# Attention of a macaron block unrolled by batch, with work reordered around each batch's matrix

### What does this kernel compute?

```
x = x + 0.5 * ffn(layernorm(x), router_w, wg, wu, wd)      # 8 experts, top 2, capacity 1.25
x = x + attn(layernorm(x), Wq, bq, Wk, bk, Wv, bv, Wo, bo)
x = x + 0.5 * ffn(layernorm(x), router_w, wg, wu, wd)      # the same weights
# attn, x is (4, 2048, 256), 16 heads of 16:
q = softmax(split_heads(x @ Wq + bq), axis=-1) * s
k = softmax(q, axis=-2) * s                                # over the 2048 rows
v = split_heads(x @ Wv + bv)
ctx = einsum('bhnd,bhne->bhde', k, v)                      # 16 x 16 for each head
out = merge_heads(einsum('bhnd,bhde->bhne', q, ctx)) @ Wo + bo
```

### Which lines change?

The loop over batches 1 and 2 is written out. At a batch's last step TensorE computes the outputs' second bank behind the keys instead of before them, and VectorE adds it in the next step, ahead of the masking. In the step with the chain, ScalarE normalizes the rows of the group after next before the matrix's high half, so GpSimd takes that group's powers first. VectorE inverts the sums of the keys after the masking, takes the reciprocals of the query sums before it waits for the matrix's maximum, and takes the first bank's head maximum of the next group while it waits for the matrix's high half. TensorE places the broadcast of the maximum between two halves of the queries. ScalarE rounds the queries' high half before it copies the products out.

```diff
-        def batches(eng, body):
-
-            body(-1, range(QUADS))
-            body(0, range(QUADS))
-            with eng.Fori(0, B - 2) as i:
-                body(i + 1, range(QUADS))
+        def batches(body):
+
+            for b in range(-1, B - 1):
+                body(b, range(QUADS))
             body(B - 1, range(QUADS - 1))
...
+                    elif j == 0 and in_batches(b - 1):
+                        if far:
+                            power(*far)
+                        norm_low(*ahead)
                     elif ahead:
                         norm_low(*ahead)
-                    if far and not (ahead and opens(*ahead)):
+                    if far and not (ahead and opens(*ahead)) and not (j == 0 and in_batches(b - 1)):
                         power(*far)
...
-                    _, ahead, _, now, _, _ = quads(b, j)
+                    far, ahead, _, now, _, _ = quads(b, j)
                     first = now and opens(*now)
                     if now and not first:
                         queries_exp(*now)
                     if isinstance(b, int) and b == B - 1 and j == QUADS - 2:
                         ffn_high(sems[1], 0)
+                    chain = j == 0 and in_batches(b - 1)
+                    if ahead and not (j == 1 and in_batches(b - 1)):
+                        norm_x(*ahead)
                     if ahead:
-                        norm_x(*ahead)
                         norm_hi(*ahead)
                     if first:
                         queries_exp(*now)
-                    if j == 0 and in_batches(b - 1):
+                    if chain and far:
+                        norm_x(*far)
+                    if chain:
                         m2_hi(b - 1)
                     if now:
                         keys_exp(*now)
+                        queries_hi(*now)
                     if j == QUADS - 1 and in_batches(b):
                         products_out(b)
-                    if now:
-                        queries_hi(*now)
...
-            def finish(b, j):
+            def finish(b, j, banks=(0, 1)):
 
                 q = QUADS * b + j
-                for k in range(2):
+                for k in banks:
...
+            def head_max(b, j, k):
+
+                dve.wait_ge(at.q, 2 * (QUADS * b + j) + k + 1)
+                ch.mark(dve.tensor_reduce(qmax[:, k * 2 * H:(k + 1) * 2 * H], by_head(bank[2 + k][:, :]), AX.X, ALU.max))
+
+            def center(b, j, banks=(0, 1)):
 
                 q, q3 = QUADS * b + j, heads_of(j)
                 part = [slice(k * 2 * H, (k + 1) * 2 * H) for k in range(2)]
-                for k in range(2):
-                    dve.wait_ge(at.q, 2 * q + k + 1)
-                    ch.mark(dve.tensor_reduce(qmax[:, part[k]], by_head(bank[2 + k][:, :]), AX.X, ALU.max))
+                for k in banks:
+                    head_max(b, j, k)
                 ch.wait()
...
+            def invert_sums():
+                ch.mark(dve.reciprocal(qsum, qsum))
+
             def soften(b, j):
 
                 q3 = heads_of(j)
-                ch.step(dve.reciprocal(qsum, qsum))
+                ch.wait()
                 dve.scalar_tensor_tensor(q3, q3, HS * QTOP, bc(qsum, 2, DH), mult, mult).then_inc(at.qs, 1)
...
             def m2_sums(m):
                 dve.wait_ge(at.gt, QUADS * (m + 1))
-                ch.step(dve.reciprocal(zr[:, :], bank[5][:, 0:KD]))
-                ch.mark(dve.tensor_scalar(zr[:, :], zr[:, :], HS, None, mult))
+                ch.step(dve.tensor_scalar(zr[:, :], bank[5][:, 0:KD], 1.0 / HS, None, mult))
+                ch.mark(dve.reciprocal(zr[:, :], zr[:, :]))
 
             def body(b, steps):
                 for j in steps:
-                    far, _, _, now, _, done = quads(b, j)
+                    far, _, turned, now, _, done = quads(b, j)
                     m = b - 1 if in_batches(b - 1) else None
                     chain = m is not None and j == 0
                     last = isinstance(b, int) and b == B - 1
...
                     if first:
                         stats(*far)
                     if now:
-                        center(*now)
+                        center(*now, (1,) if m is not None and j == 1 else (0, 1))
                     if last and j == QUADS - 2:
                         first_norm(ch_b, parts_b)
-                    if chain:
-                        m2_sums(m)
                     if far and not first:
                         stats(*far)
                     if chain:
+                        if in_batches(b - 2):
+                            finish(b - 2, QUADS - 1, (1,))
                         m2_ctx(m)
+                        m2_sums(m)
                     if done and j == 1:
                         finish(done[0], 0)
                     if now:
                         sum_heads(*now)
                     if chain:
                         m2_out(m)
+                    if now:
+                        invert_sums()
+                    if chain:
                         m2_top(m)
                     if now:
                         soften(*now)
                     if chain:
                         m2_scale(m)
+                        head_max(*turned, 0)
                         m2_lo(m)
                     if last and j == QUADS - 3:
                         dve.wait_ge(at.lo, made(B * QUADS))
                         first_stats(ch_b, parts_b)
                     if done and j:
-                        finish(*done)
-
-            def looped(b, steps):
-                if isinstance(b, int):
-                    body(b, steps)
-                else:
-                    ch.enter(b - 1, LOOP_STEPS)
-                    body(b, steps)
-                    ch.leave(B - 2)
+                        finish(*done, (0,) if j == QUADS - 1 else (0, 1))
...
-            def queries(b, j, k):
+            def queries(b, j, k, halves=(0, 1)):
                 q = QUADS * b + j
                 wait_for(pe, at.cent, q)
-                if opens(b, j) and k == 0:
+                if halves[0] == 1:
+                    pass
+                elif opens(b, j) and k == 0:
                     pe.wait_ge(at.lo, 1)
                     spin(bank[4], wq16[:, 0].rearrange("p k d -> p (k d)"), 7)
                     pe.wait_ge(xt_first, 16)
                 elif k == 0 or opens(b, j):
                     pe.wait_ge(xt_in[j % 2], turned_by((b, j)))
-                for t in range(2):
+                for t in halves:
                     for n, (a, w) in enumerate(HALVES):
                         for d in range(KD):
                             i = pe.matmul(bank[2 + k][:, t * D:(t + 1) * D], at_xt[j % 2][:, 2 * k + t, a * KD + d, :],
                                           wq16[:, w, d, :], start=(n == 0 and d == 0), stop=False)
                     i = pe.matmul(bank[2 + k][:, t * D:(t + 1) * D], bq_one[:, :], bq16[:, :], start=False, stop=True)
-                i.then_inc(at.q, 1)
+                if halves[-1] == 1:
+                    i.then_inc(at.q, 1)
 
             def keys(b, j):
 
...
                                           stop=(j == QUADS - 1 and t == G4 - 1 and m == KD - 1 and a == 1))
                 i.then_inc(at.gt, 1)
 
-            def finish(b, j):
+            def finish(b, j, banks=(0, 1)):
                 q = QUADS * b + j
                 if j == 0:
                     pe.wait_ge(at.m_lo, b + 1)
-                pe.wait_ge(qt_in[j % 2], turned_by((b, j)))
-                for k in range(2):
+                if banks[0] == 0:
+                    pe.wait_ge(qt_in[j % 2], turned_by((b, j)))
+                for k in banks:
                     if j:
                         pe.wait_ge(at.x2, 2 * q + k - 1 + 2)
                     for t in range(2):
...
             def body(b, steps):
                 for j in steps:
                     _, _, turned, _, past, done = quads(b, j)
-                    if j == 0 and in_batches(b - 1):
+                    chain = j == 0 and in_batches(b - 1)
+                    if chain:
                         m2_out(b - 1)
                     if done and j:
-                        finish(done[0], j if j > 1 else 0)
+                        finish(done[0], j if j > 1 else 0, (0,) if j == QUADS - 1 else (0, 1))
                     if turned:
                         queries(*turned, 0)
-                    if j == 0 and in_batches(b - 1):
+                    if chain:
                         m2_turn(b - 1)
-                    if turned:
+                        queries(*turned, 1, (0,))
+                        m2_spread(b - 1)
+                        queries(*turned, 1, (1,))
+                    elif turned:
                         queries(*turned, 1)
-                    if j == 0 and in_batches(b - 1):
-                        m2_spread(b - 1)
                     if done and j == 1:
                         finish(*done)
                     if past:
                         keys(*past)
```

(23 more changed lines are left out.)

### What did one profiled run look like?

The page is one execution under the profiler, slowest core; times in us unless marked ns, Lnnn a source line. Parts: engine busy times, 40 slices in busy tenths (PEclk is TensorE's granted clock), DMA queues, the critical chain, the costliest instruction groups (busy, mean ns, idle before and its releaser), DMA issues.

```text
span 1743.4 us, 36162 instructions
## 1 busy us (share of the span) xinstructions
PE 1586.5 (91%) x12981; PEld 1100.1 (63%) x12981; DVE 1114.6 (64%) x2380; ACT 844.6 (48%) x1372; POOL 749.3 (43%) x627
## 2 busy tenths in 40 slices
PE   5659999999999999977899866999999999999997
PEld 4535758485766667565787754474848575666756
DVE  8988484767676675526888887646555555546451
ACT  5645344354444444526775664444444444444352
POOL 7513524343443425036776642343334344342503
PEclk9999999999999999987999855999999999999999
DMA  8764616253443525037776551452525343342402
GB/s 271 254 172 124 132 47 122 67 125 61 107 77 91 93 75 93 4 70 187 158 158 149 182 176 30 121 119 66 114 59 111 67 97 73 90 83 81 86 7 31
DMA packets 277626, 184.31 MB, mean 106 GB/s; under 512 B 176426, under 2 KB 264244, under 8 KB 277556
## 3 DMA queue, kind: packets, MB, share of 16 engines
q1 hardware_dynamic: 246836, 140.76, 29.9%
q0 software_dynamic: 30720, 42.62, 15.4%
HBM read 91.04 MB, written 55.06 MB: 84 GB/s over the span
## 4 chain that ended last, share of the span: by engine, by line
PE 77%; DVE 9%; ACT 4%; issue 3%; another core or an unknown queue 3%; POOL 2%; DMA 2%; DVEq 0%; SPq 0%; ACTq 0%; POOLq 0%
PE bank L1777 44%; PE bank L1789 23%; PE bank L1833 1%; ACT xt L811 1%; PE bank L1724 1%; PE bank L1756 1%; DMA w_u<-rows 1%; PE bank L1667 1%; PE bank L1845 1%; DVE unit_buf L1388 1%; PE bank L1865 1%; POOL rows L563 1%; DVE xn L1119 1%; DVE xn L1266 1%
## 5 line engine op out<-in xcount | busy, mean ns | idle before, releaser
L1388 DVE SCALAR_TENSOR_TENSOR unit_buf<-bank,sc_cur,xn 128x512 f32<-128x512 f32 (+1 forms) x384 | 253.4, 660 | 400.9 <-PE bank L1777 320.1
L1777 PE MATMUL bank<-xT,w_u 128*128 128x512 f16 (+1 forms) x2304 | 479.4, 344 | 8.1 <-DVE unit_buf L1388 8.1
L1777 PE MATMUL bank<-xT,rows 128*128 128x512 f16 (+1 forms) x2304 | 477.8, 343 | 7.5 <-ACT xn L862 3.8
L862 ACT ACTIVATE xn<-bank,sc_cur 128x512 f32<-128x512 f32 (+1 forms) x384 | 236.0, 615 | 435.2 <-PE bank L1777 366.0
L1789 PE MATMUL bank<-w_d,xs 128*128 128x256 f16 x3840 | 424.0, 273 | 0.0
L1789 PEld LDWEIGHTS bank<-w_d,xs 128*128 128x128 f16 x3840 | 375.3, 98 | 47.1 <-issue 0.5
L1777 PEld LDWEIGHTS bank<-xT,w_u 128*128 128x128 f16 x2304 | 224.8, 98 | 201.2 <-DVE unit_buf L1388 11.3
L1777 PEld LDWEIGHTS bank<-xT,rows 128*128 128x128 f16 x2304 | 216.1, 97 | 170.1 <-ACT xn L862 5.0
L501 POOL DMA_INDIRECT gat<-rows_d,id_next x160 | 168.8, 1055 | 262.6 <-issue 201.2
L1394 DVE TENSOR_TENSOR xs<-unit_buf,xs 128x512 f16<-128x512 f32 (+1 forms) x384 | 227.6, 593 | 1.6
L868 ACT ACTIVATE xs<-unit_buf 128x512 f16<-128x512 f32 (+1 forms) x384 | 211.9, 552 | 27.0 <-DVE unit_buf L1388 26.5
(11 more groups left out here) (245 smaller groups left out, 1651.9 us busy)
## 6 DMA issues: line engine op xcount, KB each, us to landing
rows_d<-rows SPq DMA_DIRECT2D x32, 512.0 KB, 4.3
raw_gu<-in_L_ffn_wg SPq DMA_DIRECT2D x16, 1024.0 KB, 6.3
raw_gu<-in_L_ffn_wu SPq DMA_DIRECT2D x16, 1024.0 KB
raw_d<-in_L_ffn_wd SPq DMA_DIRECT2D x16, 1024.0 KB, 5.2
x_d<-xs SPq DMA_DIRECT2D x1, 8192.0 KB, 33.1
out_x<-xs SPq DMA_DIRECT2D x16, 512.0 KB, 3.7
xs<-in_L_attn_x SPq DMA_DIRECT2D x7, 1024.0 KB, 7.2
xs<-x_d SPq DMA_DIRECT2D x6, 1024.0 KB, 6.4
```

The lines of the kernel that those rows point to most:

```text
L862: act.activation(act_s[:, u % 2, 0:w], bank[u % 2][:, 0:w], ACT.Silu, scale=sc_cur[:, 3:4]).then_inc(S.s_ready, 1)
L1388: dve.scalar_tensor_tensor(h32[:, u % HB, 0:w], bank[2 + u % 2][:, 0:w], sc_cur[:, 4:5], act_s[:, u % 2, 0:w], mult, mult).then_inc(S.h32_ ...
L1777: mm = pe.matmul(bank[2 * m + u % 2][:, 0:wide(u)], wgu[m][:, w, k, f * P:(f + 1) * P], xT[:, a * KD + k, SPAN[c]], start=(j == 0 and k == ...
```

### What were the times without the change?

| what | value |
| --- | --- |
| median of 3 runs | 1738.64 us (1737.36 to 1742.07) |
| the profiled execution, its span | 1745.25 us, 1743.4 us |
| busy in the whole span: TensorE, VectorE, ScalarE, GpSimd | 91%, 64%, 48%, 43% |
| first and last queries matmul (L1833) | 788.9 and 943.2 us |
| three matrix chains begin at about | 844, 885 and 926 us |
| TensorE busy in 850 to 930 us, four stretches of 20 us | 19.04, 18.41, 20.00, 18.29 us |
| VectorE busy in the same stretches | 18.64, 17.06, 17.94, 17.48 us |
| granted clock in the same stretches | 1.00, 0.94, 0.98, 1.00 |

### What was expected?

TensorE and VectorE were taken as almost full in the attention's matrix chains, so only waits could be saved: twice 0.7 plus three times 1.1, or 4.7 us, plus about 1 us of clock, some 5.7 us; 1733 us, range 1726 to 1740.

### Did it help?

Slower: a run takes 0.68% more time than it did.

The changed kernel takes 1753.3 us (median of 11 runs, 1748.97 to 1762.56), the kernel before, run beside it, 1741.24 us (11 runs, 1737.36 to 1748.63). The ratio is 1.0068, with a 95% interval of 1.0049 to 1.0087: it is slower by 8.5 to 15 us. The profiled execution has a span of 1752.4 us, 9.0 us over that of before.

The account below looks back on a forecast made before the run.

Parts of the forecast that it names:

- TensorE's 0.69 us before the context product is filled, at two matrices: At the second and third matrix, the moved half of an output fills TensorE's wait, counted as 0.7 us each.
- The worst case: Moved half delays context product and masking by 0.7 us each, clock falls at more matrices, 1744 us; chance of slower 0.10.
- VectorE's 0.79 us and ScalarE's 3.17 us of idle time are used, and the rows come earlier: At three matrices, head maximum and row normalization fill waits: 0.7 us by the earlier rows' transpose, 0.4 us for VectorE.
- About 1 us from the missing loop branch or the filled wait, at the second matrix: Four matmuls take 2.04 instead of 1.12 us after the clock falls; sparing that returns about 1 us.
- The 0.92 us before the output product stays: On TensorE at a matrix, this wait is not removed, as masking must still follow the product.
- Nothing behind the attention changes: After the attention stage all stays the same, so the whole gain, some 5.7 us, passes to the end.

### Why was the prediction wrong?

The forecast was 1733 us, about 6 us faster; the kernel became about 12 us slower, at 1753.3 us against 1741.24 us. **The main cause is that the moved half of the older outputs held back a DMA transpose in SyncE's list.** The transpose of the new queries overwrites what the older outputs read, so it waits for both banks of them. SyncE issues its transfers in the order of its list. Moved behind the keys, the second bank came later; the transpose of the next group's rows, ready long before, stood behind in the same list. It was issued 5.94 us after its rows were ready, against 0.65 us before. TensorE then waited 4.87 us for it at the second matrix and 4.54 us at the third, and the transpose of the matrix's maximum, on which the rest of the chain waits, stood behind the queries that needed it. With these two transposes turned in SyncE's list, and nothing else, the changed kernel became 0.3% faster than the kernel before (ratio 0.997, 0.9945 to 0.9994). With the half moved alone in the old kernel with its loop written out, it took 1769.63 us, against 1758.76 us without the move.

The profile accounts for the size. Between the maskings of the four matrices (the step that cuts each context product to its heads) 129.17 us pass in the changed kernel, 116.76 us with the transposes turned. Of the 12.4 us between them, 6.8 lie behind the second matrix's masking and 5.6 behind the third's. At the second, 4.87 us are the wait. Three sixes of query matmuls behind it took, start of the first to start of the fourth, 5.30 us instead of 3.55 us, or 1.75 us more, as the granted clock had fallen to 0.50 (1.44 us for six matmuls against 0.82 us). That makes 6.6 of the 6.8 us.

The Trainium skill, page "DMA: Bandwidth & Descriptors", section "Anatomy of one DMA — SWDGE (gpsimd) path", states that DMA engines do not wait on semaphores: the wait happens on the issuing sequencer before dispatch. By that rule one blocked transfer holds all that come after it in its issuer's list, though the DMA engines are free. The traces agree, for transposes issued by SyncE: the rows' transpose was held for 5.94 us, and from 877.0 to 880.8 us the DMA engines' busy share was 0.00. The same page, section "Silent corruption: two transposing streams in flight at once", states that transposes issued from two engines can corrupt each other when they are in flight together, and that the later stream must wait until the earlier has completed. No run here shows it, but it means that moving one of the two to another issuer would not simply free it.

Point by point:

- *TensorE's 0.69 us before the context product is filled, at two matrices.* That wait went, but it was worth nothing: with the half put back alone the three intervals were 0.8 us shorter than with the half moved and the transposes turned, and the kernel's time was the same, 1757.59 us, in both. This was the step that failed, and not in size only: the 1.4 us of gain for two matrices was a loss of 12.4 us. It counted the move as a matter of TensorE and VectorE, and left out SyncE, which waits for those outputs before it sends the queries' transpose, and then the rows'.
- *The worst case was the half delaying the masking, with a fallen clock, 1744 us.* It looked at the right move, and at the wrong engine. What it described did happen, but it was small: at the second matrix the context product started 1.17 us after the last keys, against 0.77 us before, and up to the masking 2.26 us passed, against 2.19 us. Beside the kernels without the moved half, the interval up to that masking was 0.4 us longer (changed kernel against half put back, 40.00 and 39.60 us) and 0.8 us longer (old kernel with its loop written out, 40.93 and 40.16 us). The clock did fall, but during the wait for the late transpose.
- *VectorE's 0.79 us and ScalarE's 3.17 us of idle time are used, and the rows come earlier; 1.1 us a matrix, 0.7 of it through the rows' transpose.* The waits did fall, to 0.19 and 1.27 us at the first matrix. With the half put back, the intervals were 115.98 us, against 117.60 us in the kernel with the loop written out alone: 1.6 us for three matrices, where 3.3 us were forecast. One reason is that ScalarE's part acts at two matrices, not three: in the last batch no group is left to normalize early, and at the third matrix ScalarE still waited 3.23 us, against 3.06 us with the loop written out alone. In whole-kernel time the gain is not shown (1757.59 against 1758.76 us, and the runs of the two kernels overlap).
- *About 1 us from the missing loop branch or the filled wait, at the second matrix.* With the loop written out alone the intervals shrank by 1.7 us, and the slow product there went from 2.04 to 1.13 us although the idle time before it stayed 0.82 us. So no filled wait was needed for it, and what remains is the loop. But the gain is not where it was forecast: the interval behind that product shrank by only 0.49 us, the two others by 0.63 and 0.60 us. In whole-kernel time the loop written out gave a ratio of 0.998 (0.996 to 1.0), so most of the 0.3% of the kernel with the transposes turned may be the loop's.
- *The 0.92 us before the output product stays.* It fell to 0.52 us at the first matrix, and did so with the loop written out alone as well.
- *Nothing behind the attention changes.* The three intervals grew by 9.85 us, inside the measured 8.5 to 15 us. In the profiled pair the changed kernel also entered the attention about 4 us earlier and lost 3.6 us behind the fourth masking; these are single executions, and the cause of that rest stays open.

### What carries over to other kernels?

Before a piece of work is moved later, list everybody who waits on its semaphore, the DMA issuer above all, and then what stands behind that waiter in its list. In a list that is worked in order, a transfer with a late condition belongs behind the transfers that are ready and urgent. A reordering that was meant to fill 0.7 us on the fullest engine can cost nearly ten times that through an engine that the table of busy times does not even show, so look at the issuer's own waits first.

### What did the runs show of the hardware?

In the looped kernel the clock fell at the second matrix (0.60 granted from 887 to 890 us) and four matmuls took 2.04 us. With only the loop written out, TensorE was idle for nearly the same times before the two products (0.69 and 0.82 us, against 0.77 and 0.82 us), yet the clock was 1.00 from 885 to 892 us and the matmuls took 1.13 us, as they did in the profiles of all five kernels with the loop written out. The place is the one where the loop's second trip begins; where the loop is entered and where it is left, at the first and the third matrix, the same matmuls took 1.12 and 1.13 us. The looped kernel has one profile only, and whether the branch leads to the lower clock, and how, was not tried.

The waits of 4.48 to 4.87 us for the late transpose, in the two kernels that have it, were followed each time by matmuls at half speed, the lower of the clock's two levels (1.2 instead of 2.4 GHz). The clock fell while TensorE still waited: in the changed kernel TensorE stopped at 883.3 us, the granted clock was 1.00 up to 886 us, 0.84 in the next us and 0.50 from 887 us. Waits of 1.42 to 1.47 us in the kernel with the transposes turned were followed by matmuls at full speed (0.81 to 0.82 us for six). The length of the wait alone does not decide it: 3.14 us of waiting came before six matmuls of 1.46 us in one profile and of 0.83 us in another.

A transpose in the list of an issuer can be late though its source is ready and the DMA engines are idle. The number that shows it is the time from the end of the operation that makes the source to the issue: at the second and third matrix 0.16 to 0.65 us in the four kernels without the late condition ahead of it, and 5.94 to 6.43 us in the two with it.
